# Storing x0 twice in DRAM and loading each x0b tile as four bands from two copies

### Which function is being tuned?

```python
xk = x0                                   # (B, M=32, D=16)
for W in (W0, W1, W2):                    # W: (M, h, 64)
    xk = relu(einsum('bmd,bhd,mhk->bkd', x0, xk, W))
    outs.append(sum(xk, axis=2))
```

### What does the change do?

x0_dram gets a first dimension of two copies. ScalarE stores each x0 once into either copy. The band of partitions 32 to 95 is split into two of 32, so that a group is loaded in four issues; of the two bands of a field one reads copy 0 and the other copy 1. The counts of the semaphores follow, and the increments of the parts of the first chunk that are spread (12 becomes 16) add up to the same total of four bands.

```diff
-BANDS = ((0, (M, P - M)), (NT, (0, M)), (NT, (P - M, P)))
+COPIES = 2
+BANDS = ((0, 0, (M, P // 2)), (1, 0, (P // 2, P - M)), (0, NT, (0, M)), (1, NT, (P - M, P)))
...
-        x0_dram = nc.dram_tensor("x0_dram", (NCH, 2, M, PAIR), f32, kind="Internal").ap()
+        x0_dram = nc.dram_tensor("x0_dram", (COPIES, NCH, 2, M, PAIR), f32, kind="Internal").ap()
...
-                for first, (lo, hi) in BANDS:
-                    src = x0_dram[c, p, first + TG * g:first + TG * (g + 1), :].rearrange("(o m) n -> o (m n)", o=1)
+                for copy, first, (lo, hi) in BANDS:
+                    src = x0_dram[copy, c, p, first + TG * g:first + TG * (g + 1), :].rearrange("(o m) n -> o (m n)", o=1)
                     sp.dma_start(x0b[lo:hi, p, TG * g:TG * (g + 1), :].rearrange("p t n -> p (t n)"),
                                  src.to_broadcast([hi - lo, TG * PAIR])).then_inc(x0b_in[p][g], 16)
...
-            sp.wait_ge(x0_stored[1], 32)
+            sp.wait_ge(x0_stored[1], 32 * COPIES)
...
-                    sp.wait_ge(x0_stored[p], 16 * (c + 2))
+                    sp.wait_ge(x0_stored[p], 16 * COPIES * (c + 2))
...
-                for h in range(2):
-                    act.dma_start(x0_dram[0, p, h * M // 2:(h + 1) * M // 2, :].rearrange("m (d n) -> (m d) n", n=P),
-                                  x0_t[:, p, h * P:(h + 1) * P]).then_inc(x0_stored[p], 16)
+                for copy in range(COPIES):
+                    for h in range(2):
+                        act.dma_start(x0_dram[copy, 0, p, h * M // 2:(h + 1) * M // 2, :]
+                                      .rearrange("m (d n) -> (m d) n", n=P),
+                                      x0_t[:, p, h * P:(h + 1) * P]).then_inc(x0_stored[p], 16)
...
-                for p in range(2):
-                    act.dma_start(x0_dram[c, p, :, :].rearrange("m (d n) -> (m d) n", n=4 * K),
-                                  x0_t[:, p, :]).then_inc(x0_stored[p], 16)
+                for copy in range(COPIES):
+                    for p in range(2):
+                        act.dma_start(x0_dram[copy, c, p, :, :].rearrange("m (d n) -> (m d) n", n=4 * K),
+                                      x0_t[:, p, :]).then_inc(x0_stored[p], 16)
...
-                act.activation(dst, src, ACT.Copy).then_inc(x0b_in[0][t // TG], 12)
+                act.activation(dst, src, ACT.Copy).then_inc(x0b_in[0][t // TG], 16)
...
-                dve.tensor_copy(dst, src).then_inc(x0b_in[0][t // TG], 12)
+                dve.tensor_copy(dst, src).then_inc(x0b_in[0][t // TG], 16)
```

More of the change, by code:

```diff
@@ L415, in store_first @@
                 act.wait_ge(x0_copied, p + 1)
-                for h in range(2):
-                    act.dma_start(x0_dram[0, p, h * M // 2:(h + 1) * M // 2, :].rearrange("m (d n) -> (m d) n", n=P),
-                                  x0_t[:, p, h * P:(h + 1) * P]).then_inc(x0_stored[p], 16)
+                for copy in range(COPIES):
[3 more added lines that the diff above has]
+                                      x0_t[:, p, h * P:(h + 1) * P]).then_inc(x0_stored[p], 16)
             def store_x0(c):
                 for p in range(2):
-                    act.wait_ge(x0_stored[p], 16 * (c + 1))
+                    act.wait_ge(x0_stored[p], 16 * COPIES * (c + 1))
                 act.wait_ge(x0_turned, c + 2)
@@ L528, in load_mlp @@
                 for p in range(2):
-                    act.wait_ge(x0_stored[p], 16 * (NCH + 1))
+                    act.wait_ge(x0_stored[p], 16 * COPIES * (NCH + 1))
                 act.dma_start(wt1_b[0:K + D, :], w_top1[P:3 * K + D, :]).then_inc(top_in, 16)
@@ L809, in spread_first @@
                     before, before_half = first_tile(i - 2, by_act)[:2]
-                    pe.wait_ge(x0b_in[0][before // TG], 12 * (2 * (before % TG) + before_half + 1))
+                    pe.wait_ge(x0b_in[0][before // TG], 16 * (2 * (before % TG) + before_half + 1))
                 by_halves(made, select[:, t, :], parts_t[:, half * GRP:(half + 1) * GRP])\
```

### What does the profiler show before the change?

How to read it: one execution, slowest core, us unless ns; L and a number is a source line. 1 busy time by engine, 2 the same in 40 slices (tenths; PEclk the granted TensorE clock), 3 DMA queues, 4 the chain that set the end, 5 groups by cost and what they waited for, 6 DMA issues and landing times.

```text
span 378.6 us, 4817 instructions
## 1 busy us (share of the span) xinstructions
PE 324.2 (86%) x1754; PEld 122.0 (32%) x1754; DVE 307.4 (81%) x297; ACT 168.7 (45%) x264; POOL 218.0 (58%) x171
## 2 busy tenths in 40 slices
PE   0032959979996999899999999989999998999994
PEld 0031323233332343233334333323333333233343
DVE  2711499899999889899999999789989987889631
ACT  0122556573834456652563745636337482440212
POOL 2877777773384777868667776759704041840020
PEclk9996899989998999999999999999999999999996
DMA  9501001999589999992999999939999999000000
GB/s 165 68 6 21 8 9 21 283 259 247 145 270 281 289 257 223 225 230 78 303 261 246 243 246 243 235 114 265 261 253 257 268 269 225 11 2 0 0 2 2
DMA packets 23964, 64.29 MB, mean 170 GB/s; under 512 B 12642, under 2 KB 16484, under 8 KB 16708
## 3 DMA queue, kind: packets, MB, share of 16 engines
q1 hardware_dynamic: 10964, 58.84, 60.8%
q10 hardware_dynamic: 8880, 4.08, 5.2%
q0 software_dynamic: 4096, 1.06, 2.5%
HBM read 62.90 MB, written 1.05 MB: 169 GB/s over the span
## 4 chain that ended last, share of the span: by engine, by line
PE 33%; DMA 29%; DVE 12%; issue 10%; POOL 8%; ACT 3%; SPq 3%; ACTq 0%; DVEq 0%; POOLq 0%
DMA x0b<-x_dram 27%; PE acc L817 24%; DVE z_v L721 8%; PE q_ps L777 5%; POOL z_g L364 4%; SPq L299 3%; PE x_ps L777 3%; POOL rows L340 2%; POOL z_g L357 2%; DMA z_g<-base_first 1%; ACT x_ps L445 1%; ACT x0b L482 1%; DVE half_sums L657 1%; DVE rows L645 1%; PE q_ps L885 1%
## 5 line engine op out<-in xcount | busy, mean ns | idle before, releaser
L721 DVE TENSOR_TENSOR z_v<-x_ps,x0b 128x1024 f32<-128x1024 f32 x217 | 250.7, 1215 | 21.8 <-PE acc L817 13.0
L817 PE MATMUL acc<-z_v,w_sb 128*64 128x512 f32 x888 | 215.9, 607 | 9.4 <-DVE z_v L721 8.7
L357 POOL TENSOR_TENSOR z_g<-x_pool,x0b 128x1024 f32<-128x1024 f32 x39 | 94.4, 2439 | 96.9 <-ACT x_pool L470 39.3
L340 POOL DMA_INDIRECT rows<-table,ids_all x96 | 90.8, 946 | 30.3 <-issue 27.4
L817 PEld LDWEIGHTS acc<-z_v,w_sb 128*64 128x64 f32 x888 | 66.1, 139 | 127.2 <-issue 87.1
L445 ACT ACTIVATE x_ps<-acc 64x512 f32<-64x512 f32 x58 | 33.1, 570 | 47.9 <-PE acc L817 47.3
L817 PE MATMUL acc<-z_g,w_sb 128*64 128x512 f32 x156 | 41.2, 598 | 1.7 <-POOL z_g L357 1.5
L364 POOL DMA_INDIRECT z_g<-table,ids_first x32 | 32.6, 1019 | 16.2 <-issue 9.4
L470 ACT ACTIVATE x_pool<-relu_out 64x512 f32<-64x512 f32 x60 | 37.7, 629 | 1.0
L817 PE MATMUL acc<-z_a,w_sb 128*64 128x512 f32 x140 | 35.8, 593 | 0.0
L441 ACT ACTIVATE z_a<-x_ps 128x1024 f32<-128x1024 f32 x21 | 21.5, 1025 | 28.4 <-PE acc L817 20.3
(11 more groups left out here) (76 smaller groups left out, 151.1 us busy)
## 6 DMA issues: line engine op xcount, KB each, us to landing
x0b<-x_dram SPq DMA_DIRECT2D x56, 512.0 KB, 15.8
x0b<-x_dram SPq DMA_DIRECT2D x112, 256.0 KB, 17.4
rows<-table,ids_all POOLq DMA_INDIRECT x96
w_sb<-w ACTq DMA_DIRECT2D x8, 128.0 KB, 5.3
x_dram<-x_t ACTq DMA_DIRECT2D x6, 128.0 KB, 1.9
z_g<-table,ids_first POOLq DMA_INDIRECT x32, 2.3
parts<-w_top ACTq DMA_DIRECT2D x1, 512.0 KB, 24.3
x0b<-w ACTq DMA_DIRECT2D x1, 256.0 KB, 4.5
```

The lines of the kernel that those rows point to most:

```text
L340: pool.indirect_dma_start(rows[:, f, :], None, table, bass.IndirectOffsetOnAxis(ids_all[:, c, f:f + 1], 0)).then_inc(gathered, 16)
L357: pool.tensor_tensor(z_g[:, k % RING_G, :], x_pool[:, p, :], x0b[:, p, t, :], ALU.mult).then_inc(z_g_made, 1)
L721: dve.tensor_tensor(z_v[:, k % RING_V, :], x_ps[:, p, :], x0b[:, p, t, :], ALU.mult).then_inc(z_v_made, 1)
L817: last = pe.matmul(acc[grp * K:(grp + 1) * K, p, :], w, z[:, grp * GRP:(grp + 1) * GRP], start=start, stop=stop)
```

### How fast was the old version?

| | before |
|---|---|
| median of 3 runs | 381.2 us (379.49 to 381.36) |
| the profiled execution / its span | 380.75 us / 378.6 us |
| TensorE busy | 324.2 us (86%) |
| VectorE busy | 307.4 us (81%), of it 217 products of 1,215 ns |
| ScalarE / GpSimd busy | 168.7 us / 218.0 us |
| the load queue of SyncE | 58.84 MB, 60.8% of 16 engines' span |
| issues of x0b loads | 168, median 495 ns; 56 of 512 KB, 112 of 256 KB |
| stores of x0 | 6 of 128 KB, 4 of 64 KB |
| share of the chain that ended last | TensorE 33%, DMA 29% (x0b loads 27%), VectorE 12% |

### What did the forecast say?

The prediction took VectorE and the x0b broadcast loads to pace the kernel almost equally from about 136 to 324 us. It summed 381.2 + 1.8 (stores) - 0.5 (better rate) = 382.5 us, with 8 chances in 10 for 374 to 389 us.

### What happened to the run time?

The edit cost 5.8% of the run time.

The changed kernel took 402.57 us (median of 6 runs, 402.08 to 403.86) against 381.28 us (379.49 to 381.67) in the same session: a ratio of 1.0575 with a 95% interval of 1.0539 to 1.061, so 21.3 us slower. The profiled execution took 402.08 us with a span of 399.8 us.

A forecast was written before the change was run, and what follows sets the result against it.

The forecast's parts named there:

- The loads pace the kernel, and slower loads cost nearly their full length: From about 136 to 324 us, x0b loads and VectorE pace almost equally; slower loads cost close to their full length.
- Faster loads give back little: In the x0b loads: faster ones can give back at most the 7.8 us that VectorE sat idle for x0b.
- The same bytes in four issues instead of three leave the rate within 3%: In the x0b loads: same bytes, four issues per group instead of three, rate expected to stay within 3%.
- a gain of 0.5 us: In the x0b loads: perhaps 0.5 us gained from a slightly better rate, set against the stores' 1.8 us.
- a rival on the faster side: Reads of one row collide, x0b loads become 8% shorter, ending at 375.5 us; faster by over 0.5% given 0.35.
- Reads of one row by many engines are not the main limit: In the x0b loads: a second copy helps only if such reads limit the rate; 258 against 221 to 230 GB/s opposes that.
- More issues cost nothing, as 32 of them fit into a load's time: In the x0b loads: 32 issues at 0.5 us are 16 us, well under a load's 33 us, so issuing isn't the limit.
- The stores cost 1.8 us on the chain: ScalarE issues two more in each first store, at 0.45 us, at two places on the chain: 1.8 us.

### Why was the prediction wrong?

**The main cause.** The change cuts the band of partitions 32 to 95 into 32 to 63 and 64 to 95, and after that every load issue lies within one half of the 128 partitions (0 to 63 or 64 to 127). The loads then run at about 230 GB/s, where they had reached 241 to 272 in most stretches, and the two engines that make the products wait for them. With the cut alone, one copy of x0 and no additional stores, the kernel took 404.9 us against 380.7. With all of the change but the same band cut by tile, so that both issues still span partitions 32 to 95, it took 388.3 us against 382.6: 1.6% more than the kernel before, where the change took 5.75% more. And with two issues of 512 KB instead of four, one for partitions 0 to 63 and one for 64 to 127, it took 420.4 us at 214 to 216 GB/s: fewer and larger issues are no help if each stays in one half.

The traces' packets fit this. Of the 7,168 packets of 8 KB that load x0b, counted from the duration that each trace records for a packet; the last column is the time with at least one packet of the loads under way:

```
                                    340 ns or less   under 400 ns   median   under way
kernel before                             873            1352       519 ns   243.7 us
changed kernel                             52              83       559 ns   264.5 us
the cut alone, one copy                    96             151       558 ns   265.7 us
old bands, two copies                    1144            1903       502 ns   233.8 us
old bands, 56 tiny issues more            740            1313       534 ns   250.9 us
32 to 95 as even and odd                  168             384       529 ns   251.5 us
two issues, one in each half               48              71       606 ns   281.1 us
```

The kernel cut by tile, which sends half of its bytes in packets of 4 KB, had packets under way for 248.1 us. The commonest short duration is 309 ns, 8,192 B / 309 ns = 26.5 GB/s for an engine; 606 ns is nearly its double. In the kernel before a fifth of the packets still took under 400 ns, with the change one in a hundred.

The Trainium skill, page "SBUF — State Buffer", section on Door 1, has a mechanism: bit 6 of the partition number decides which eight of the sixteen DMA ports a partition belongs to, at 27.2 GB/s a port, so partitions 32 to 95 reach all sixteen and either half of them eight. The Trainium skill, same page, section "Can I just issue two DMAs to hit both halves?", adds that two transfers, one in each half, serialize and are together only 6% faster than one. The 26.5 GB/s of a short packet fits a port, and 214 to 216 GB/s fit eight of them; the changed kernel's 225 to 237 GB/s are 3 to 9% above eight ports' 218. That this is the mechanism here is argued from these rates and packet times; no run sees the ports themselves.

**Step by step.**

- *The loads pace the kernel, and slower loads cost nearly their full length.* Right: packets of the loads were under way 20.8 us longer, VectorE's wait for x0b rose from 7.8 to 26.7 us, and the span grew by 21.2 us. (The prediction counted six loads between 136 and 324 us; the trace has five there, and seven in all. The forecast does not hang on it.)
- *Faster loads give back little.* Nothing speaks against it: in the profiled execution with the old bands and two copies the loads were under way 9.9 us less than before, VectorE's wait fell by 2.9 us, and the span was 1.6 us longer.
- *The same bytes in four issues instead of three leave the rate within 3%.* This step failed. In the sum it stood as a gain of 0.5 us; the loads took 8.5% longer, 264.5 against 243.7 us. The prediction counted bytes and issue time and put the destination partitions of an issue at nothing without a reason. In the stretches that it had read at 258 and 272 GB/s the changed kernel moved 206 (at a DMA share of 0.89) and 231. The clue lay in its own rows: loads of one kind ran at 221 GB/s in one place and 272 in another, with full DMA engines, so something held the packets back at times, and the prediction asked only about the source. It named a rival on the faster side, and none that would slow the loads.
- *Reads of one row by many engines are not the main limit.* Not settled. In the four bands, where the cut already slows the loads, one copy and two gave the same rate (220 and 225 GB/s in the first stretch compared, 226 and 226 in the second). With two copies and the old three bands the loads of the one traced execution ran at 267, 273 and 247 GB/s, where they had run at 257, 227 and 246 before, but the kernel was not faster (388.0 us), and only a quarter of the bytes read the second copy.
- *More issues cost nothing, as 32 of them fit into a load's time.* Off in size: 56 tiny issues added to the kernel before cost 1.1% (4.2 us; 1.1 to 7.4 us by the interval). That is the smaller part of the loss.
- *The stores cost 1.8 us on the chain.* The pieces are there, two more of 0.45 us at two places. In the profiled execution they hardly show, as an early DMA happened to take 1.8 us less (2.69 against 4.49 us) and the first load was issued at 65.5 us, before at 65.0. The kernel with two copies and the old bands took 3.7 to 10.2 us more than before; how much of this is the stores' is not shown. With the four bands, leaving out the second copy and its stores made the kernel no faster (404.9 us).

**What stays open.** With the 64 partitions divided into even and odd ones, so that both issues span both halves, the kernel took 396.4 us: the first load ran at 277 GB/s, faster than before, the later ones at 231 to 250. Whether the shorter run of packets on each engine, or the engines falling out of step with each other, holds those back was not separated, nor whether the first load gained by its partitions or by its two copies. The order of the bands in a group was never varied. The effects don't add up either: additional issues cost 1.1% alone and the second copy 1.8%, but the kernel cut by tile, which has both, only 1.6%; the intervals are too wide to say how they combine.

### What carries over to other kernels?

When a load is bound by the DMA engines, look at which partitions each issue covers before its size or its source: here 64 partitions across the middle (32 to 95) were loaded faster than 0 to 63, and one issue faster than two that divide it at 64. Where such a band has to be divided, divide it along the row: that cost 1.6% here, additional issue and second copy included, and the cut at 64 cost 5.75%. A DMA share of 1.0 is not a rate; compare GB/s between stretches that move the same thing, and ask of every spread what it could be besides the cause that the change is meant for.

### What did the hardware show that was not expected?

- Two issues of 512 KB a group were slower than three (one of 512, two of 256 KB) and slower than four of 256 KB: 214 to 216 GB/s, against 227 to 257 (before) and 225 to 226 (the change) in the same three stretches.
- In the same four bands a second copy of the 8 KB rows in DRAM changed nothing that shows: 404.9 us with one copy (ratio 1.0644) and 402.6 us with two (1.0575). In three bands its one trace has loads under way for 233.8 us instead of 243.7, without a gain in time.
- Sixteen packets of 16 bytes put behind each band of 64 partitions raised VectorE's wait for x0b from 7.8 to 15.7 us, though they add only 56 x 16 x 16 B = 14 KB in all; the time rose by 1.1%.
